# Building a 1152x1024 weight product from seven half-size products per row-block pair

### What does this kernel compute?

```python
# cond: x (2048 rows x 1024), one language id for each 64 rows
logits = x @ Wr.T + 5 * one_hot(id)            # 8 experts
topw, topi = top_k(logits, 2)
gates = sum(one_hot(topi) * softmax(topw)[..., None])
h = einsum('btd,erd->bter', x, A)               # rank 16 per expert
y = x @ W.T + 2 * einsum('bter,bte,eor->bto', h, gates, B)
# ffn, on y
lora = sum over n of (y @ lora_A[n].T) @ (lora_B[n] * 2 * lora_weights[n]).T
out = x + y @ W_ffn.T + bias + lora
```

### What does the change do?

The blocks of M are made in pairs. For each p of 0 to 3, row blocks p and p + 4 of W and the four quarters of F give four blocks of M (B11, B12, B21, B22), formerly by 8 block products of half depth (12 matmuls each), now by 7. F's quarters are Y11, Y12 (which is never split), Y21 and Y22; their sums are U1 to U4, and those of W's blocks are V1 to V4 (X22 is the plain block). P1 and P2 give B11, which is copied out; minus P2 is written into a PSUM bank, P3 and P6 are added on it, and so on, so that T1, T3 and T4 stand in PSUM banks. BF is made by four half-depth products as before, over Y11, Y21, Y22 and U1. W's pieces are loaded a second time for the V sums. VectorE makes the U and V sums and most of the low parts; GpSimd makes those of W's blocks, of V1, X22 and U4. The layout of SBUF is new. The main stage keeps its products and order.

The diff, cut to its core. The hi_ functions are ScalarE copies to a high part, the lo_ functions the matching subtractions; u1, u2 and u3 are one 128x1024 VectorE operation for each half q.

```diff
+M_PRODUCTS = [(0, "P3")]
+M_MADE = []
+for _p in range(KH):
+    M_PRODUCTS += [(_p, "P6"), (_p, "P7"), (_p, "P5")] + ([(_p + 1, "P3")] if _p + 1 < KH else []) + [(_p, "P4")]
+    M_MADE += ([(_p - 1, "T4"), (_p - 1, B21)] if _p else []) + [(_p, "T3"), (_p, "T2"), (_p, "T1")]
...
+            def load_v(p):
+                for name, block, half in (("V4", p, 1), ("V2", p, 0), ("V1", p + KH, 0), ("X22", p + KH, 1)):
+                    sp.dma_start(v_raw(p, name), w_blocks[block, :, halves[half]]).then_inc(v_loaded[p], 16)
...
+                  .then_inc(ids_loaded, 16)
+            load_v(0)
+            sp.wait_ge(p1_done, KH)
+            load_v(1)
+            sp.wait_ge(y_lo_done, nth(Y_LO, "Y22", 1))
+            sp.wait_ge(y_lo_done, nth(Y_LO, "U3", 1))
+            sp.wait_ge(y_lo_done, nth(Y_LO, "U2", 1))
+            sp.wait_ge(u4_lo_done, 2)
+            sp.wait_ge(bf_product, BF_MADE[1])
+            load_v(2)
+            load_v(3)
...
+            def copy_p2(p):
+                act.wait_ge(p2_done, p + 1)
+                nc.scalar.activation(minus_p2(p), ps[:, p, :], ACT.Copy, scale=-1.0).then_inc(minus_p2_copied, 1)
...
+            def hi_v(p, *names):
                 for name in names:
-                    if p == 2:
-
-                        act.wait_ge(t_lo_done, t_done("T4", 1))
-                    if p == 3:
-
...
+                        act.wait_ge(u4_lo_done, 2)
+                    nc.scalar.activation(v_part(p, name, 0), v_raw(p, name), ACT.Copy).then_inc(v_hi_done, 1)
...
+            def set_w(p):
+                act.wait_ge(m_product, m_product_at(p, "P6"))
+                if p == 0:
+                    act.wait_ge(b11_lo_done, 3)
+                elif p == 1:
+                    act.wait_ge(ft_added, len(FT_ADDED))
+                else:
+                    act.wait_ge(m_lo_done, m_made_at(p - 2, "T4"))
+                    act.wait_ge(b21_summed, p - 1)
+                nc.scalar.activation(w_bank(p), q_bank(p), ACT.Copy).then_inc(w_set, 1)
...
-            hi_w(7)
-            hi_t(2, "T3", "T2", "T4")
-            read_block(12)
-            read_block(13)
-            hi_w(8)
-            read_block(14)
-            read_block(15)
-            hi_t(3, "T1")
+            hi_ft0(4, 5)
+            copy_p1()
+            hi_ft0(6, 7)
+            hi_w("W1")
+            read_b11(0)
+            hi_w("W2")
+            copy_p2(1)
+            hi_y("Y22", 0)
+            hi_w("B")
+            hi_y("Y22", 1)
+            copy_p2(2)
+            hi_y("U1", 0)
+            hi_y("U1", 1)
+            read_b11(1)
+            hi_w("W3")
+            hi_y("U3", 0)
+            hi_y("U3", 1)
+            copy_bf()
+            hi_v(0, "V4", "V2")
+            read_b11(2)
+            hi_v(0, "V3", "V1", "X22")
+            copy_p2(3)
+            hi_bf_part(0)
+            set_q(0)
+            read_b11(3)
+            hi_y("U2", 0)
+            hi_y("U2", 1)
+            for p in range(KH):
+                if p >= 1:
+                    hi_m(p - 1, "T4")
+                    hi_m(p - 1, B21)
+                if p == 0:
+                    hi_y("U4", 0)
+                    hi_y("U4", 1)
+                if p + 1 < KH:
+                    hi_v(p + 1, "V4", "V2")
+                    set_q(p + 1)
+                set_w(p)
+                if p + 1 < KH:
+                    hi_v(p + 1, "V3")
+                hi_m(p, "T3")
+                hi_m(p, "T2")
+                if p + 1 < KH:
+                    hi_v(p + 1, "V1", "X22")
+                else:
+                    hi_x("A11", 0)
+                    hi_x("A12", 0)
+                hi_m(p, "T1")
+                if p + 1 < KH:
+                    hi_m(p, B22)
+                if p == 0:
+                    hi_bf_part(1)
             set_banks(0)
-            read_block(16)
-
-            act.wait_ge(m_product, 17)
-            hi_x("A11", 0)
-            hi_x("A12", 0)
-            hi_t(3, "T3", "T2", "T4")
-
...
+            def lo_v(p, name):
+                lo(v_part(p, name, 1), v_raw(p, name), v_part(p, name, 0), v_hi_done, v_hi_at(p, name),
+                   v_lo_done[name])
...
-                lo_w(n)
+            pool.wait_ge(w_front_lo, 1)
+            lo_w("W0", start=KH)
+            lo_w("W1")
+            lo_w("W2")
+            lo_w("B")
+            lo_w("W3")
+            lo_v(0, "V1")
+            lo_v(0, "X22")
+            lo_u4(0)
+            lo_u4(1)
+            for p in range(1, KH):
+                lo_v(p, "V1")
+                lo_v(p, "X22")
...
+            def u4(q):
+                dve.wait_ge(u_summed, nth(U_SUMS, "U2", q))
+                dve.wait_ge(ft0_lo, KD)
+                dst = f_raw[0][2 + q][:, :]
+                nc.vector.tensor_tensor(dst, y_piece(y_hi["Y21"], q).bitcast(f32), f_raw[0][q][:, :], sub)\
+                  .then_inc(u_summed, 1)
+                dve.wait_ge(u_summed, nth(U_SUMS, "U4 begun", q))
+                nc.vector.tensor_tensor(dst, dst, y_piece(y_lo["Y21"], q).bitcast(f32), add).then_inc(u_summed, 1)
...
+            def sum_v(p):
+                dve.wait_ge(v_loaded[p], 64)
+                nc.vector.tensor_tensor(v_raw(p, "V3"), v_raw(p, "V2"), v_raw(p, "V1"), sub).then_inc(v_summed, 1)
+                dve.wait_ge(v_summed, v_summed_at(p, "V3"))
+                nc.vector.tensor_tensor(v_raw(p, "V1"), v_raw(p, "V1"), v_raw(p, "X22"), add).then_inc(v_summed, 1)
+                dve.wait_ge(v_summed, v_summed_at(p, "V1"))
+                nc.vector.tensor_tensor(v_raw(p, "V2"), v_raw(p, "V1"), v_raw(p, "V2"), sub).then_inc(v_summed, 1)
+                dve.wait_ge(v_summed, v_summed_at(p, "V2"))
+                nc.vector.tensor_tensor(v_raw(p, "V4"), v_raw(p, "V4"), v_raw(p, "V2"), sub).then_inc(v_summed, 1)
+            def lo_v(p, name):
+                dve.wait_ge(v_hi_done, v_hi_at(p, name))
+                nc.vector.tensor_tensor(v_part(p, name, 1), v_raw(p, name), v_part(p, name, 0).bitcast(f32), sub)\
+                  .then_inc(v_lo_done[name], 1)
+            def set_v(p):
+                dve.wait_ge(m_product, m_product_at(p, "P3"))
+                if p == 0:
+                    dve.wait_ge(b11_lo_done, 2)
+                elif p == 1:
+                    dve.wait_ge(ft_added, len(FT_ADDED))
+                else:
+                    dve.wait_ge(m_lo_done, m_made_at(p - 2, "T3"))
+                    dve.wait_ge(t2_summed, p - 1)
+                nc.vector.tensor_tensor(v_bank(p), minus_p2(p), q_bank(p), sub).then_inc(v_set, 1)
...
+            def sum_t2(p):
+                dve.wait_ge(m_hi_done, m_made_at(p, "T3"))
+                if p >= 1:
+                    dve.wait_ge(m_lo_done, m_made_at(p - 1, "T2"))
+                    dve.wait_ge(b21_summed, p)
+                nc.vector.tensor_tensor(t2_raw[:, :], v_bank(p), b11_raw(p), add).then_inc(t2_summed, 1)
...
+            def sum_b21(p):
+                dve.wait_ge(m_product, m_product_at(p, "P4"))
+                if p + 1 < KH:
+                    dve.wait_ge(m_lo_done, m_made_at(p, B22))
+                else:
+                    dve.wait_ge(m_lo_done, m_made_at(p - 1, B21))
+                    dve.wait_ge(t2_summed, p + 1)
+                nc.vector.tensor_tensor(b_raw[:, :], w_bank(p), t2_raw[:, :], add).then_inc(b21_summed, 1)
...
-            read_block(1)
-            add_ft(1, 5, 6, 7)
-            read_block(2)
+            add_ft(1, 0, 1)
+            lo_b11(0)
+            first_minus_p2()
+            add_ft(1, 2, 3)
+            u1(0)
+            add_ft(1, 4, 5, 6)
+            u1(1)
+            add_ft(1, 7)
+            u3(0)
+            u3(1)
+            lo_y("Y22", 0)
+            lo_y("Y22", 1)
+            u2(0)
+            u2(1)
             for e in range(E):
                 ins = nc.vector.memset(rank[:, :, e:e + 1], float(E - e))
...
+            sum_v(0)
+            lo_b11(1)
+            lo_y("U1", 0)
+            lo_y("U1", 1)
+            lo_b11(2)
+            lo_v(0, "V4")
+            lo_v(0, "V2")
+            lo_v(0, "V3")
+            lo_bf_part(0)
+            lo_b11(3)
+            lo_y("U2", 0)
+            set_v(0)
+            lo_y("U2", 1)
+            lo_y("U3", 0)
+            lo_y("U3", 1)
+            for p in range(KH):
+                if p >= 1:
+                    set_v(p)
+                    lo_m(p - 1, "T4")
+                    sum_b21(p - 1)
+                    lo_m(p - 1, B21)
+                if p == 0:
+                    u4(0)
+                    u4(1)
+                if p + 1 < KH:
+                    sum_v(p + 1)
+                    lo_v(p + 1, "V4")
+                    lo_v(p + 1, "V2")
+                sum_t2(p)
+                lo_m(p, "T3")
+                lo_m(p, "T2")
+                if p + 1 < KH:
+                    lo_v(p + 1, "V3")
+                else:
+                    lo_x("A11", 0)
+                    lo_x("A12", 0)
+                    s3(0)
+                    s1(0)
```

(255 more changed lines are left out.)

487 lines of the change are left out of this document (206 added, 281 removed).

### Where does the old version spend its time?

One profiled execution on the slowest core, in us unless ns is written; L12 is line 12 of the kernel. 1 busy time (PEld: TensorE's weight loads), 2 busy tenths in 40 slices (PEclk: granted clock), 3 DMA queues, 4 the chain that ended last, 5 costly groups with the idle time before them and its releaser, 6 DMA issues.

```text
span 325.3 us, 4118 instructions
## 1 busy us (share of the span) xinstructions
PE 320.0 (98%) x1532; PEld 267.9 (82%) x1532; DVE 184.4 (57%) x418; ACT 93.7 (29%) x164; POOL 30.4 (9%) x23
## 2 busy tenths in 40 slices
PE   8999999999999999999999999999999999999996
PEld 6688888888888888988888888898898898888884
DVE  4855176454630499868808816826844853871621
ACT  2965243333431534323203202311311320320000
POOL 0268150202210000000000000000000000000000
PEclk9999999999999999999999999999999999999999
DMA  7693022022011436174064064053233315310012
GB/s 286 253 320 111 1 66 64 1 64 66 24 40 66 133 129 221 39 226 162 2 226 161 2 194 170 26 162 131 97 114 144 131 58 197 135 64 34 32 46 83
DMA packets 16661, 36.48 MB, mean 112 GB/s; under 512 B 2818, under 2 KB 3842, under 8 KB 16642
## 3 DMA queue, kind: packets, MB, share of 16 engines
q1 hardware_dynamic: 16640, 36.22, 32.2%
q10 hardware_dynamic: 2, 0.00, 0.0%
HBM read 27.83 MB, written 8.39 MB: 111 GB/s over the span
## 4 chain that ended last, share of the span: by engine, by line
PE 96%; DMA 2%; DVE 0%; issue 0%; SPq 0%; ACT 0%
PE ps L1050 47%; PE ps L988 9%; PE ps L987 9%; PE ps L990 9%; PE ps L1039 9%; PE ps L1061 2%; PE ps L1059 2%; PE ps L1060 2%; DMA lora<-in_lora_ab 2%; PE ps L934 1%; PE ps L931 1%; PE ps L925 1%; PE ps L949 1%; PE ps L953 1%; PE ps L958 1%; PE ps L1070 1%
## 5 line engine op out<-in xcount | busy, mean ns | idle before, releaser
L827 DVE TENSOR_TENSOR x_nat<-ps,x_nat 128x512 f32<-128x512 f32 x56 | 38.5, 691 | 72.4 <-PE ps L1061 62.1
L1050 PE MATMUL ps<-diff,x_S 128*128 128x512 f32 x288 | 68.6, 393 | 0.0
L1050 PEld LDWEIGHTS ps<-diff,x_S 128*128 128x128 f32 x288 | 53.5, 188 | 11.0
L987 PE MATMUL ps<-f_hi,w_lo 128*128 128x512 f32 x136 | 52.9, 389 | 0.0
L988 PE MATMUL ps<-f_lo,w_hi 128*128 128x512 f32 x136 | 52.9, 389 | 0.0
L1050 PE MATMUL ps<-direct,x_A 128*128 128x512 f32 x192 | 44.8, 389 | 0.0
L1050 PEld LDWEIGHTS ps<-direct,x_A 128*128 128x128 f32 x192 | 36.0, 188 | 7.5
L413 ACT ACTIVATE x_S<-raw_S 128x512 fp32r<-128x512 f32 x32 | 19.0, 626 | 57.0 <-PE ps L1050 46.5
L990 PE MATMUL ps<-f_hi,w_hi 128*128 128x512 f32 x136 | 33.6, 389 | 0.0
L1039 PEld LDWEIGHTS ps<-aw,raw_A 128*128 128x128 f32 x256 | 30.7, 190 | 0.5
L1039 PE MATMUL ps<-aw,raw_A 128*128 128x136 f32 x256 | 30.9, 279 | 0.0
(11 more groups left out here) (109 smaller groups left out, 334.8 us busy)
## 6 DMA issues: line engine op xcount, KB each, us to landing
raw_A<-in_xt SPq DMA_DIRECT2D x32, 256.0 KB, 3.0
x_nat<-in_xn SPq DMA_DIRECT2D x16, 512.0 KB, 4.0
out_t<-x_nat SPq DMA_DIRECT2D x32, 256.0 KB, 2.2
raw<-in_w_blocks SPq DMA_DIRECT2D x9, 512.0 KB, 3.5
raw<-in_ffn_w SPq DMA_DIRECT2D x8, 512.0 KB, 7.0
lora<-in_lora_ab SPq DMA_DIRECT2D x2, 512.0 KB, 4.6
bias_row<-in_bias SPq DMA_DIRECT2D x1, 512.0 KB, 4.4
aw<-in_a SPq DMA_DIRECT2D x1, 512.0 KB, 5.8
```

The source lines that it names most:

```text
L827: nc.vector.tensor_tensor(quarter, ps[:, 3 * (q % 2) + bank, :], quarter, add).then_inc(done, 1)
L987: nc.tensor.matmul(dst, lo[:, c, :], f_hi[h][:, c, :], start=(c == 0), stop=False)
L1050: ins = nc.tensor.matmul(dst, x[:, i, c, :], right(RIGHT[name], c, j), start=(first and n == 0), stop=(n == 3 * KH - 1), skip_group_check= ...
```

### What were the times without the change?

| | before |
|---|---|
| median of 3 runs | 326.99 us (326.91 to 545.65) |
| the profiled execution | 327.13 us, span 325.3 us |
| TensorE (PE) busy | 320.0 us, 98% of the span |
| VectorE (DVE) busy | 184.4 us, 57% |
| ScalarE (ACT) busy | 93.7 us, 29% |
| GpSimd (POOL) busy | 30.4 us, 9% |
| chain that ended last | PE 96%, DMA 2% |
| granted TensorE clock | 1.00 |
| M and BF on PE | 11.48 to 115.92 us |

### Did it help?

The kernel now needs 7.5% more time.

The kernel got slower: 351.7 us median (348.91 to 352.81, 4 runs) against 327.14 us before, a ratio of 1.0746 with a 95% interval of 1.0719 to 1.0772. One of the four runs of the kernel before was a slow one of 545.65 us that the ratio leaves out; the other three took 326.91 to 327.29 us. The prediction was 337 us with a range of 322 to 348 us.

The account below looks back on a forecast made before the run. TensorE, 98% busy, was taken to bound the whole kernel. From 327 us, less 10.9 for matmuls, plus 13 up to P5(0), 6.6 for p = 1 and 2 and 2 at the handover, about 338 us; predicted 337, range 322 to 348.

Parts of the forecast that it names:

- Matmuls removed: Stage of M: the change takes away 4 x 12 = 48 matmuls, 10.9 us; a TensorE that stays full would end at 316 us.
- P5(0), the product for which TensorE was to wait longest: Stage of M, p = 0: waiting for set_w(0) behind sum_v(1), it starts near 70 us, not 56; 12 to 14 us lost.
- The waiting between VectorE and GpSimd: Ahead of P5(0): VectorE operations last longer beside GpSimd's, some 8 to 10 us in all.
- 3.3 us lost twice: For p = 1 and 2, after P4(p-1): 8.7 us of sums, copies and waits, only 5.4 us covered by P6 and P7.
- 2 us at the handover to the main stage: Start of the main stage: 2 us more lost, since bias and B21 come late.
- 21.6 us of waits: Losses forecast for TensorE up to the main stage: 13 us, 6.6 us and 2 us.
- The way to the other side: Early part: VectorE and GpSimd overlap better, only 4 us of waits left, 320 us; chance of over 2% faster 0.10.

### Why the prediction failed: the waits were forecast, their second cost in clock was not

The prediction was 337 us with a range of 322 to 348; the kernel took 351.7 us. The direction held, the size did not.

- **Main cause of the outcome.** The change moves work from TensorE, which has 48 matmuls (10.9 us) less, to VectorE, whose busy time in the stage of M rose from 51.1 to 93.3 us. TensorE then waits 23.4 us, 20.3 of them for short ScalarE copies that stand in ScalarE's list behind copies of VectorE's V sums, and loses 11.1 us more because the matmuls behind the waits run at half clock. Each part was shown on the chip. With only the U2, U3 and U4 sums on VectorE cut to an eighth of their columns and nothing reordered, the kernel took 339.9 instead of 351.7 us. With VectorE's work as it was and only ScalarE's set_w copies (each opens the PSUM bank that P5 and P4 wait for) put ahead of the V copies, it took 340.3 us. With 92 useless matmuls in the gaps, and the lists of VectorE and ScalarE as they were, it took 343.0 us.
- **Matmuls removed (48, 10.9 us): right.** The trace counts 1484 matmuls instead of 1532, with 0.227 us between starts at full clock.
- **P5(0), the product for which TensorE was to wait longest, starts near 70 us, 12 to 14 us lost up to there: right in mechanism, too small.** It started at 74.96 us, 19 us later than the 56 us of a full TensorE: 15.8 us of waits (1.3 + 4.6 + 9.9) and 3.0 us of matmuls at half clock. The chain was the one named: VectorE's queue, its V sums for p = 1, ScalarE's copies of V4 and V2, then set_w(0). The waiting between VectorE and GpSimd, put at 8 to 10 us, measured 11.6 us. The gap of 4.6 us stands ahead of P1(3), the last product of the B11 blocks, and has the same origin: ScalarE's copy of minus P2(3) stands behind V's copies, which wait for VectorE. It was not foreseen as a gap of its own.
- **3.3 us lost twice, for p = 1 and 2: right.** Both waits were 2.9 us. With set_w ahead of V's copies in every round, no product waited for set_w any more.
- **2 us at the handover to the main stage: right.** It was 1.8 us, for ScalarE's bias write.
- **The step that failed: a wait was priced at its own length.** The sum had 21.6 us of waits, near the measured 23.4, and nothing for what comes after them. In each of five places TensorE stood still for 1.8 to 9.9 us and then ran 8 to 24 matmuls with the granted clock at 0.50 (1.2 GHz) in part or in all of them. These matmuls took 11.1 us longer than at the full pace of 2.4 GHz, 0.1 us of it at each place for the restart. With fillers that kept the clock at 1.00, 8.7 us came back. The sum with this term is 337 + 11 = 348 us, the upper end of the range, and with the measured waits in place of the forecast ones some 350 us. The Trainium skill, page "TensorE: Matmul & The Clock Gate", section "Wait — 56ns, not 53.3ns?", gives 426.7 ns from start to start for 512 columns at 1.2 GHz; the trace agrees (0.43 us). At 2.4 GHz the page has 215.7 ns, while the trace shows 226.6 ns for these matmuls, and the measured figure is the one used here.
- **The way to the other side (320 us, if the early queue were nearly hidden)** did not come about. Even with three changes of order together (set_w first, the copy of minus P2(3) ahead of V's copies, GpSimd's low parts of U4 after VectorE's V sums) the kernel took 338.2 us. TensorE then waited mostly for VectorE, which was busy for 36.8 of 39 us from 43 to 82 us. The saving in matmuls was not to be had by these changes of order; the order of VectorE's own list was not changed in any run, and 6.8 us of the waits left are for its set_v, behind the work of a whole round. Whether a better split of the low parts over VectorE, ScalarE and GpSimd would give it was not tried.

### What carries over to other kernels?

Before taking matmuls from a full TensorE, add up what the replacement costs the elementwise engines up to each product that needs it. Compare in time, not in busy share: VectorE's share was only 65% over the span, yet it had no free time where it mattered. In an in-order list, put the short copy that TensorE waits for ahead of copies that wait for another engine's sums. And price a wait of a few microseconds in a full TensorE as the wait and the slow matmuls after it: here 11.1 us on top of 23.4.

### What did the runs show of the hardware?

- Useless matmuls can pay: 92 of them in TensorE's gaps kept the granted clock at 1.00 over the run instead of 0.956 and saved 8.7 us (343.0 for 351.7 us).
- Not every wait was followed by a lower clock. In the profiled runs the matmuls ran at full pace after waits of 1.2 to 1.6 us and at half pace after every one of 4.4 us and more. In between it went both ways. With minus P2(3) copied first, P5(1) and P5(2) both waited 2.90 us; the matmuls of P5(1) then ran at 0.43 us from start to start and those of P5(2) at 0.23. The wait of 1.8 us ahead of the main stage was followed by slow matmuls after the change (7.35 us for 24), and not with that copy first (3.02 us for 12).
- The kernels with such waits also scatter more from run to run: 348.91 to 352.81 us after the change, 342.91 to 343.45 us with the gaps filled. The run of 348.91 us had a granted clock of 0.974, the other three of the kernel after the change 0.956.
- When GpSimd's work was moved away from two VectorE sums, the same blocking hit the next two VectorE operations (5.07 us for 1.29). In the traces before and after the change, VectorE operations with both inputs in SBUF that began while GpSimd was at work, where a row shows one singly, ended some 0.5 us or more after GpSimd's operation. Those with an input in PSUM kept their 0.69 us.
